# Sums of the first product in two halves of the partitions, their projection on 64 rows of the array at a time

## The diff under test

The sums of the first product are kept as 128 x 256: nodes 0 to 255 on the lower 64 partitions, 256 to 511 on the upper 64. Their flush writes the two halves by two operations each. The weight is loaded into both halves of the partitions, by one more transfer. The four matmuls of a projection alternate between the two halves of the array's rows, and their results lie in two PSUM banks (`ps_t` and `ps_y` become one tile of two banks). The plan's estimate for a projection goes from 1.0 to 0.6.

```diff
-US = {..., "project": 1.0, ...}
+US = {..., "project": 0.6, ...}
...
-        w0 = sb("w0", [C, C])
+        w0 = sb("w0", [P, C])
-        agg = sb("agg", [C, B])
+        agg = sb("agg", [P, B // 2])
-        ps_t = pb("ps_t", [P, B])
-        ps_y = pb("ps_y", [P, B])
-        ps_x = ps_y[:, :KT * C].rearrange("p (k c) -> p k c", c=C)
+        ps_ty = pb("ps_ty", [P, 2, B])
+        ps_t, ps_y = ps_ty[:, 0, :], ps_ty[:, 1, :]
+        ps_x = ps_ty[:, :, :KT // 2 * C]
...
-        CONSTS = 12
+        CONSTS = 13
...
-                    for dst, src in ((w0[:, :], w0_in), ...
+                    for dst, src in ((w0[:C, :], w0_in), (w0[C:, :], w0_in), ...
...
+            halves_of = ((slice(0, C), slice(0, B // 2)), (slice(C, P), slice(B // 2, B)))
...
-                def add(dst, product, side):
+                def add(product, side):
+                    if product == 1 and (1, row) in group["ends"]:
+                        for to, of in halves_of:
+                            if (product, row) in touched:
+                                last = nc.vector.tensor_tensor(agg[to, :], bank[side, of], part[side, row, of], ALU.add)
+                            else:
+                                last = nc.vector.tensor_copy(agg[to, :], bank[side, of])
+                        return last
...
+                def add_other(product, side, other):
+                    if product == 1 and (1, row) in group["ends"]:
+                        for to, of in halves_of:
+                            last = nc.vector.tensor_tensor(agg[to, :], bank[other, of], agg[to, :], ALU.add)
+                        return last
+                    dst = target(product, side)
+                    return nc.vector.tensor_tensor(dst, bank[other, :], dst, ALU.add)
...
-                step(1, nc.vector.tensor_tensor(x1[:, row, :, :], x1[:, row, :, :], ps_x, ALU.add))
+                step(1, nc.vector.tensor_tensor(x1[:, row, :, :].rearrange("p (h k) c -> p h (k c)", h=2),
+                                                x1[:, row, :, :].rearrange("p (h k) c -> p h (k c)", h=2), ps_x, ALU.add))
...
-                for i in range(KT):
-                    last = nc.tensor.matmul(ps_x[:, i, :], agg[:, i * P:(i + 1) * P], w0[:, :], start=True, stop=True)
+                for i in range(KT // 2):
+                    for half, side in enumerate((slice(0, C), slice(C, P))):
+                        last = nc.tensor.matmul(ps_x[:, half, i * C:(i + 1) * C], agg[side, i * P:(i + 1) * P],
+                                                w0[side, :], start=True, stop=True)
```

More of the change, by code:

```diff
@@ L20 @@
 FIRST = ((15, 16), (12, 15), (8, 12), (0, 8))
-US = {"double": 3.46, "single": 1.74, "block": 2.53, "landing": 2.2, "project": 1.0, "turn": 0.5, "gates": 2.3,
+US = {"double": 3.46, "single": 1.74, "block": 2.53, "landing": 2.2, "project": 0.6, "turn": 0.5, "gates": 2.3,
       "flush": 0.75, "norm": 3.6, "root": 0.5, "h": 0.8, "turned": 0.65, "sigmoid": 0.65, "argument": 0.95,
@@ L341, in _ @@
                 if b == 0:
-                    for dst, src in ((w0[:, :], w0_in), (fold_l[:, 0, :], wf_in[0, :, :]), (fold_l[:, 1, :], wf_in[1, :, :]),
+                    for dst, src in ((w0[:C, :], w0_in), (w0[C:, :], w0_in), (fold_l[:, 0, :], wf_in[0, :, :]), (fold_l[:, 1, :], wf_in[1, :, :]),
                                      (fold_r[:, 0, :], wi_in[0, :, :]), (fold_r[:, 1, :], wi_in[1, :, :]),
@@ L454, in target @@
                         return part[side, row, :]
-                    if product == 1:
-                        return agg[:, :]
                     e = GATES.index((product, row))
@@ L460, in target @@
                     return mt[e % SUMS][side, :]
-                def add(dst, product, side):
-                    if (product, row) in touched:
-                        return nc.vector.tensor_tensor(dst, bank[side, :], part[side, row, :], ALU.add)
-                    return nc.vector.tensor_copy(dst, bank[side, :])
+                def add(product, side):
[6 more added lines that the diff above has]
+                        return last
+                    if (product, row) in touched:
+                        return nc.vector.tensor_tensor(target(product, side), bank[side, :], part[side, row, :], ALU.add)
+                    return nc.vector.tensor_copy(target(product, side), bank[side, :])
+                def add_other(product, side, other):
[5 more added lines that the diff above has]
+                    return nc.vector.tensor_tensor(dst, bank[other, :], dst, ALU.add)
                 sides = {1: slice(0, C), 2: slice(C, P), 3: slice(0, C)}
@@ L476, in flush @@
                     for p in products:
-                        last = add(target(p, sides[p]), p, sides[p])
+                        last = add(p, sides[p])
                 else:
@@ L480, in flush @@
                     side, other = (slice(0, C), slice(C, P))[::1 if product != 2 else -1]
-                    dst = target(product, side)
                     halves[0] += 1
-                    add(dst, product, side).then_inc(flush_half, 1)
+                    add(product, side).then_inc(flush_half, 1)
                     dve.wait_ge(flush_half, halves[0])
-                    last = nc.vector.tensor_tensor(dst, bank[other, :], dst, ALU.add)
+                    last = add_other(product, side, other)
                 last.then_inc(flushed, 1)
```

## The computation

```python
def _ggc(x, adj, W, wih, whh, bih, bhh):
    m = adj @ (x @ W)
    gi = m @ wih.T + bih
    gh = x @ whh.T + bhh
    ...  # r, z = sigmoid, n = tanh(i_n + r * h_n)
    return (1.0 - z) * n + z * x

h = jnp.maximum(_layernorm(x, axis=-1), 0.0)
x = x + (adj @ h) @ weight
h = jnp.maximum(_layernorm(x, axis=-1), 0.0)
g = jax.nn.relu(_ggc(h, adj, W1, wih1, whh1, bih1, bhh1))
x = x + jax.nn.relu(_ggc(g, adj, W2, wih2, whh2, bih2, bhh2))
```

## Where the time went without the edit

| | before |
| --- | --- |
| time, median of 3 | 1492.41 us (1492.17 to 1492.73) |
| the profiled execution's own time | 1493.09 us |
| its span | 1491.2 us |
| tensor engine (PE) busy | 1445.6 us, 97% |
| weight loads (PEld) busy | 523.9 us |
| vector engine (DVE) busy | 527.9 us, 35% |
| chain that ended last | PE 94%, of which line 614 has 1% |
| line 614, projection | 128 matmul records, 17.6 us; 128 load records of 187 ns |
| DMA queue of the matrix | 548.44 MB, 92.3% of 16 engines' span |

### Its profile

The page is one execution under the profiler, slowest core; times in us unless marked ns, Lnnn a source line. Parts: engine busy times, 40 slices in busy tenths (PEclk is TensorE's granted clock), DMA queues, the critical chain, the costliest instruction groups (busy, mean ns, idle before and its releaser), DMA issues.

```text
span 1491.2 us, 15932 instructions
## 1 busy us (share of the span) xinstructions
PE 1445.6 (97%) x6724; PEld 523.9 (35%) x6724; DVE 527.9 (35%) x931; ACT 63.0 (4%) x123; POOL 0.2 (0%) x4
## 2 busy tenths in 40 slices
PE   2899999999999999999999999999999999999997
PEld 0233333333333333333343333333333333333454
DVE  4422121221212322333677432342250414141777
ACT  1000000000000000000010000000000000000132
POOL 0000000000000000000000000000000000000000
PEclk9999999999999999999999999999999999999999
DMA  9999999999999999999799999999999999999930
GB/s 377 421 421 421 418 395 399 370 417 364 411 374 370 394 384 378 369 358 352 273 352 421 422 421 390 390 357 366 412 360 375 398 363 416 355 415 365 409 120 29
DMA packets 78694, 551.91 MB, mean 370 GB/s; under 512 B 8984, under 2 KB 11552, under 8 KB 11808
## 3 DMA queue, kind: packets, MB, share of 16 engines
q1 hardware_dynamic: 77328, 548.44, 92.3%
q10 hardware_dynamic: 1296, 2.45, 0.4%
HBM read 548.76 MB, written 2.10 MB: 369 GB/s over the span
## 4 chain that ended last, share of the span: by engine, by line
PE 94%; DVE 4%; DMA 1%; ACT 1%; ACTq 0%; issue 0%; DVEq 0%
PE acc L600 52%; PE acc L605 35%; PE ps_g L642 3%; PE ps_g L638 1%; PE ps_y L614 1%; DMA ident<-in_ident 1%; PE ps_t L627 1%; ACTq L348 0%; DVE mt L485 0%; ACT rz L377 0%; PE ps_t L630 0%; DVE mt L464 0%; DVE part L412 0%; DVE part L414 0%; DVE y L422 0%
## 5 line engine op out<-in xcount | busy, mean ns | idle before, releaser
L600 PE MATMUL acc<-raw,y 128*64 128x512 f32 x3616 | 787.5, 593 | 0.0
L605 PE MATMUL acc<-raw,y 128*64 128x512 f32 x2528 | 563.7, 599 | 10.9 <-DVE y L422 10.9
L600 PEld LDWEIGHTS acc<-raw,y 128*64 128x64 f32 x3616 | 257.3, 137 | 505.3 <-issue 504.2
L605 PEld LDWEIGHTS acc<-raw,y 128*64 128x64 f32 x2528 | 179.1, 138 | 364.7 <-issue 347.2
L464 DVE TENSOR_TENSOR part<-acc,part 64x512 f32<-64x512 f32 x181 | 123.9, 685 | 245.1 <-PE acc L605 220.4
L465 DVE COPY part<-acc 64x512 f32<-64x512 f32 x19 | 13.0, 684 | 334.7 <-PE acc L600 331.5
L474 DVE TENSOR_TENSOR part<-acc,part 128x512 f32<-128x512 f32 x91 | 62.9, 692 | 171.8 <-PE acc L600 171.8
L485 DVE TENSOR_TENSOR part<-acc,part 64x512 f32<-64x512 f32 x173 | 119.6, 691 | 6.0
L642 PE MATMUL ps_g<-wc,mt 128*128 128x256 f32 x256 | 60.5, 379 | 0.0
L642 PEld LDWEIGHTS ps_g<-wc,mt 128*128 128x128 f32 x256 | 48.5, 190 | 8.0
L371 ACT COPY mt<-ps_t 64x512 f32<-64x512 f32 x32 | 18.5, 579 | 500.7 <-PE ps_t L627 477.4
(11 more groups left out here) (53 smaller groups left out, 225.7 us busy)
## 6 DMA issues: line engine op xcount, KB each, us to landing
raw<-in_blocks SPq DMA_DIRECT2D x521, 1024.0 KB, 9.4
out_x<-x SPq DMA_DIRECT2D x16, 128.0 KB, 1.7
x<-in_x ACTq DMA_DIRECT2D x1, 1024.0 KB, 26.3
x<-in_x ACTq DMA_DIRECT2D x1, 512.0 KB, 21.9
x<-in_x ACTq DMA_DIRECT2D x1, 384.0 KB, 18.6
x<-in_x ACTq DMA_DIRECT2D x1, 128.0 KB, 5.7
wc<-in_wh ACTq DMA_DIRECT2D x2, 64.0 KB
part<-in_wi ACTq DMA_DIRECT2D x2, 48.0 KB
```

The lines of the kernel that those rows point to most:

```text
L600: last = nc.tensor.matmul(bank[side, :], pairs[:, u["k"], kt, half, :], moving, start=opens and kt == 0, stop=closes and kt == KT - 1)
L605: last = nc.tensor.matmul(bank[side, :], pairs[:, u["k"], kt, half, :], moving, start=opens and kt < 2, stop=closes and kt >= KT - 2)
```

## Expected

The prediction took the kernel to be bound by the tensor engine wherever a projection stands. Its terms were 1492.4 - 7.2 + 0.3 + 0.7, about 1486.2 us, range 1483.5 to 1491.0.

## Measured

About level: a run takes 0.3% less time than it did.

| | before | after |
| --- | --- | --- |
| median of 9 runs | 1492.5 us (1492.12 to 1493.18) | 1488.18 us (1486.85 to 1490.33) |
| ratio | | 0.997, 95% interval 0.9962 to 0.9979 |
| the profiled execution's own time | 1493.09 us | 1488.25 us |
| its span | 1491.2 us | 1486.4 us |

The change makes the kernel 4.3 us faster. The runs after it lie further apart (3.5 us) than those before (1.1 us); the experiments come back to that.

The account below looks back on a forecast made before the run.

Parts of the forecast that it names:

- The main cause: In each projection, four pairs of weight loads take about 0.5 us in place of 0.96, saving 0.45 us, 16 times: 7.2 us.
- the loads set the pace: Inside a projection, eight loads of 188 ns into one half of the rows follow each other every 0.11 us, setting the pace.
- The gain reaches the end: Tensor engine busy for all of 80.00 us from 120 to 200 us: a microsecond taken there should reach the end.
- The wait in the first row: Sums split into two short additions; only in the first row may the tensor engine wait 0.3 us more.
- The constant: A thirteenth constant queued before the first matmul delays the start; one issue is 0.52 us, 0.7 us allowed.
- The new plan: Order of work planned anew with a shorter projection; could move the tail by a microsecond or two either way.
- The rival: In projections, loads of the two row halves still take turns: nothing saved, about 1494 us; no chance of its own given.

## Looking back

### Why the prediction was right, and where its 2 us went

It said 1486.2 us (1483.5 to 1491.0) and faster; the time is 1488.18 us, 0.997 of before (0.9962 to 0.9979).

**The main cause, as predicted: the weight loads of a projection run side by side in the two halves of the array's rows.** A projection is eight small weight loads with their matmuls. On one half of the rows they follow each other every 0.11 us, and the prediction took two halves to halve that, 0.45 us in each of 16 projections, 7.2 us. In the traces the eight loads fill 0.52 us where they filled 0.96, and from row 0 to row 15 each projection takes off 0.44 us, in both profiles taken of the changed kernel. The two banks alone are not the cause: the kernel before with its results going to two banks, but on one half of the rows, took 1492.69 us with loads of 0.96 us. Whether two halves of the rows into one bank would do was not tried. The order is not the cause either: with both matmuls of the lower half written ahead of both of the upper, the kernel took 1488.14 us with loads of 0.53 us. The price was measured once more by doing every projection twice, which added 7.3 us. That the loads set the pace, as the prediction had it, and not the loads and matmuls of one half in turn, is not shown: in the records of before a matmul starts 56 ns behind its load and the next load 56 ns behind that. The streaming alone would be faster, by an estimate from the big products, whose 512 columns take 0.43 us: 0.05 us for 64 columns.

The Trainium skill, page "TensorE: Matmul & The Clock Gate", section "LDWEIGHTS (loading the stationary operand)", has a load take its columns divided by 1.2 in ns; by that figure the estimate for these 128 is 107 ns. The pace of 112 ns in one half of the rows lies near it, but the load records themselves last 187 ns.

**The gain reaches the end, as predicted.** The profile has the tensor engine busy without a break from row 1 to the tail, and the lead of 6.73 us that the profile has at row 15 is still there at 1416 us.

**The wait in the first row was right.** The sums are written by shorter operations, two in place of one, and in row 0 the tensor engine waits for them, 0.20 us of it idle. The prediction gave it 0.3 us; from the last weight load of that product to the first of the projection it is 1.21 us in place of 0.95, 0.26 more.

**The constant was mis-sized.** The prediction gave the second copy of the weight 0.7 us, from one issue of 0.52. In the kernel before with that constant alone the first matmul started 1.1 us later, and with the copy sent behind the input x the changed kernel's first matmul started 1.3 us earlier and its median was 1486.69 us instead of 1487.91, though one of its five runs lay above that, at 1488.57. An issue was a bad measure: what the first matmul waits for is the last constant's arrival, 15 us behind its issue.

**The new plan moved nothing.** The prediction allowed a microsecond or two either way; the order of work is the same in both kernels.

**A term was missing: the clock in the tail.** Ahead of the last two gates (matmuls with the gate weights, which each row of the second and third product ends with) the tensor engine waits 2.5 and 1.6 us for the gates before. In the profile of the changed kernel the granted clock fell there and one gate took 3.37 us instead of 1.89, 1.5 us on the path that ends last. In a second profile of the same program it did not fall, so this is in some of the runs: a slow gate shows in five of seven profiles of changed kernels and in none of three with the old projection, for a reason that stays open. With matmuls whose results are not used put into these waits, no profile has a slow gate; in the changed kernel alone they took 0.6 us off, which is not clear of the spread. Beside it, 0.36 us went at 1419 us, where a step of the vector engine starts 0.50 us behind the step before it, in place of 0.15, in both profiles of the changed kernel; the trace names no cause, and it stays open.

The sum by measured terms is 1492.5 - 16 x 0.44 + 0.26 + 1.1 + 0.36 = 1487.2 us, and 1.5 us more in runs in which the clock falls. The nine runs lie from 1486.85 to 1490.33, which also holds another stretch at half clock: behind a wait of some 5 us for the last of the input, up to 53.6 us, the engine starts at half clock, and two runs of the changed kernel differed there by 1.17 us.

The rival, that the loads of the two halves take turns, is out: the eight loads fill 0.52 us, and their records begin in pairs 7 ns apart.

### What to carry to other kernels

Small matmuls on the same 64 rows followed each other every 0.11 us here: put half of the data on the other 64 partitions, and two of them run side by side. Where the work around them has another tile shape, it is worth more to give the small ones that shape too: with the weight twice on the diagonal of a 128 x 128 tile, the same projection cost another 0.3 us less, most of it at the two changes of shape that fell away. Send a constant that is needed late behind what the first matmul waits for, and in a chain at the end that leaves the tensor engine waiting for 2 us at a time, matmuls whose results are not used can hold the clock (here 1480.24 us in place of 1483.14). All three together took 0.9916 of the time of before (0.9903 to 0.993).

### What the hardware showed that was not expected

Matmuls ran in pairs even where the program had both on one half of the rows ahead of both on the other: records began in pairs 13 ns apart, against 7 ns when written in turn. The Trainium skill, page "TensorE: Matmul & The Clock Gate", section "The mechanism", has matmuls start and end in strict order, with only weight loads pulled ahead; for these float32 matmuls the measured starts (529, 542, 689, 702 ns and on) do not fit with that, if the engine got the matmuls in the order of the program, which the trace does not show, nor which half of the rows a record ran on.

The granted clock fell to half in the tail with the tensor engine at work between its waits: it had done a gate of 1.89 us, then waited 2.50, and the next gate was the slow one, 3.37 us. With the same waits it stayed up in the second profile of the same program.
